# Edge convolutions of a graph network: a group of source rows taken with the node rows as weights, 12 rows of tiles gathered

## The edit

Each turn gathers 12 tiles and takes four, which are one whole group. For it the node rows are stationary (two loads a node tile, one for each half) and 512 one-hot columns move, so that the product comes out transposed and is accumulated in the bank which the group's scan reads. The attribute matmul of that group comes last and closes the sum. The evacuation by ScalarE, its buffers and the transposing matmuls of that group are gone. The messages of the gathered groups have three banks, the taken group three others; attributes and masks are loaded four groups ahead instead of three. An unused buffer of 1120 bytes a partition is placed behind the ring of one-hots.

```diff
--- before.py
+++ after.py
@@ -62,14 +62,15 @@
 GW = GT * ET
 IT = 16
 N_IT = NE_T // IT
-FROM_POOL = 11
+FROM_POOL = 12
 RESULTS_BEFORE = {0: (0, 1), 2: (2,), 4: (3,), 7: (4,)}
 CHUNKS = tuple(range(3 * h, 3 * h + 3) for h in range(7)) + (range(21, 25),)
 NC = len(CHUNKS)
 SLOTS = (0, 3, 6, 9)
 RING = 13
-ACCS = 4
-AHEAD = 3
+ACCS = 3
+AHEAD = 4
+PAST_RING = 1120
 EARLY = 2 * FROM_POOL
 STATES_EARLY = 1
 BACK_AT = -(-4 * N // 32) * 32
@@ -166,6 +167,7 @@
             ring_hot = s1.enter_context(nc.sbuf_tensor("conv_hot", [P, RING, (IT - FROM_POOL) * ET], F16))
             ctx["hot"] = ring_hot
             ctx["root"] = nc.alloc_sbuf_tensor_at("conv_root", [P, T, F], F32, offset=convs_at + 2 * RING * (IT - FROM_POOL) * ET - 4 * T * F)
+            s1.enter_context(nc.sbuf_tensor("past_ring", [P, PAST_RING // 2], F16))
             head = ConvHead(ctx, s1)
             head.begin("c1h", "W1_edge")
             node_product(ctx, "c1w", xs, "W1_msg", "W1_root", "b1", y16=y, parked=stored, head=head, weights=weights)
@@ -1319,37 +1321,29 @@
     idx_all = c["idx_all"]
     TAKEN = IT - FROM_POOL
     TE = TAKEN * ET
-    NB = -(-TAKEN // 2)
     last_it = N_IT - 1
     LEFT = E - (EP - GW)
     LEFT_TAKEN = E - (EP - TE)
 
-    by_dma = [list(range(g * GT, min(g * GT + GT, FROM_POOL))) for g in range(-(-FROM_POOL // GT))]
-    from_dma = [min(GT, max(0, FROM_POOL - g * GT)) for g in range(GT)]
+    by_dma = [list(range(g * GT, g * GT + GT)) for g in range(FROM_POOL // GT)]
     with ExitStack() as st:
         def sb(name, shape, dt):
             return st.enter_context(nc.sbuf_tensor(f"{tag}_{name}", shape, dt))
         rows = result.rows
         gat = rows[:, 0:2 * FROM_POOL, :].rearrange("p (k j) f -> p k j f", k=2)
 
-        def taken_rows(j, n):
-
-            k = (j // 2 * 2) % 4
-            return tak[:, j - 2:j - 2 + n, :] if k else rows[:, 2 * FROM_POOL + j - j // 4 * 2:2 * FROM_POOL + j - j // 4 * 2 + n, :]
-
         hot = c["hot"]
         scanned = sb("scanned", [F, 2, GW], F32)
         back = sb("back", [ET, 2, GT * F], F32)
         attr = sb("attr", [AE, AHEAD, GW], F16)
         mk = sb("mask", [F, AHEAD, GW], BF16)
-        tak = sb("evacuated", [ET, 2, 2 * F], F16)
         need = sb("need", [1, T], I32)
         we, off = head.we, head.off
-        msg = st.enter_context(nc.psum_tensor(f"{tag}_msg", [128, 2, BANK], F32))
+        msg = st.enter_context(nc.psum_tensor(f"{tag}_msg", [128, GT - 1, BANK], F32))
         acc = st.enter_context(nc.psum_tensor(f"{tag}_taken", [128, ACCS, BANK], F32))
         tr = st.enter_context(nc.psum_tensor(f"{tag}_tr", [128, 2, BANK], F32))
-        s_zero, s_msg, s_scan, s_tr, s_back, s_hot, s_took, s_pair, s_evac = (
-            sem(f"{tag}_{n}") for n in ("zero", "msg", "scan", "tr", "back", "hot", "took", "pair", "evac"))
+        s_zero, s_msg, s_scan, s_tr, s_back, s_hot, s_took = (
+            sem(f"{tag}_{n}") for n in ("zero", "msg", "scan", "tr", "back", "hot", "took"))
         s_off = head.s_off
         s_gat = [[sem(f"{tag}_gat{k}_{g}") for g in range(len(by_dma))] for k in range(2)]
         none = rows[0:1, 2 * FROM_POOL, :].bitcast(F32) if ends else None
@@ -1360,6 +1354,10 @@
         s_ch = sem(f"{tag}_ch")
         scan_v = c["scan_d"][0:EP, :].rearrange("(g p j) f -> g p j f", j=GT, p=ET)
         halves_v = ea_d.rearrange("d h r e -> (d h r) e")
+
+        def message(i, g):
+
+            return msg[0:F, g, :] if g < GT - 1 else acc[0:F, i % ACCS, :]
 
         with nc.Block(no_gpsimd_drain=True) as block:
             @block.sync
@@ -1385,7 +1383,7 @@
                         load_group(i, g, LEFT if i == last_it and g == GT - 1 else GW)
                         if g == 1 and i + 2 < N_IT:
                             head.load_srcs(sp, i + 2, LEFT_TAKEN if i + 2 == last_it else TE)
-                sp.wait_ge(s_pair, NB * N_IT)
+                sp.wait_ge(s_took, NC * N_IT)
                 result.early(sp)
 
             @block.gpsimd
@@ -1402,7 +1400,7 @@
                     if late == 0:
                         pool.wait_ge(s_msg, (i + 1) * GT + step + 1)
                     else:
-                        pool.wait_ge(s_took, (i + 1) * (NC - 1) + 2 * step + late)
+                        pool.wait_ge(s_took, (i + 1) * NC + 2 * step + late)
 
                 def behind_first_takes(j):
 
@@ -1443,48 +1441,26 @@
             def _(pe):
                 def messages(i, g):
                     n = i * GT + g
-                    k = g % 2
+                    taken = g == GT - 1
                     pe.wait_ge(s_ea[n % AHEAD], 16 * (n // AHEAD) + 16)
-                    pe.matmul(msg[0:F, k, :], we[:, :], attr[:, n % AHEAD, :], start=True, stop=False)
-                    if from_dma[g]:
-                        pe.wait_ge(s_gat[i % 2][g], 16 * from_dma[g] * (i // 2 + 1))
-                    if from_dma[g] == 0 or (from_dma[g] < GT and i == last_it):
-                        pe.wait_ge(s_evac, NB * (i + 1))
-                    for j in range(GT):
-                        t = g * GT + j
-                        to = msg[0:F, k, j * ET:(j + 1) * ET]
-                        row = gat[:, i % 2, t, :] if t < FROM_POOL else taken_rows(t - FROM_POOL, 1)[:, 0, :]
-                        pe.matmul(to, row[:, 0:F], ident16[:, :], start=False, stop=False)
-                        last = pe.matmul(to, row[:, F:2 * F], ident16[:, :], start=False, stop=(j == GT - 1))
+                    last = pe.matmul(message(i, g), we[:, :], attr[:, n % AHEAD, :], start=not taken, stop=taken, skip_group_check=taken)
+                    if not taken:
+                        pe.wait_ge(s_gat[i % 2][g], 16 * GT * (i // 2 + 1))
+                        for j in range(GT):
+                            row, to = gat[:, i % 2, g * GT + j, :], message(i, g)[:, j * ET:(j + 1) * ET]
+                            pe.matmul(to, row[:, 0:F], ident16[:, :], start=False, stop=False)
+                            last = pe.matmul(to, row[:, F:2 * F], ident16[:, :], start=False, stop=(j == GT - 1))
                     last.then_inc(s_msg, 1)
 
                 def take(i, h):
 
                     pe.wait_ge(s_hot, i * NC + h + 1)
-                    chunk = CHUNKS[h]
                     slot = SLOTS[h % len(SLOTS)]
-
-                    def one(k, j):
-                        t = chunk[k]
-                        return pe.matmul(acc[:, (NB * i + j // 2) % ACCS, j % 2 * (2 * F):(j % 2 + 1) * (2 * F)],
-                                         hot[:, slot + k, j * ET:(j + 1) * ET], y[:, t, :],
-                                         start=(t == 0 and j % 2 == 0), stop=(t == T - 1), skip_group_check=True)
-
-                    if 0 < h < NC - 1:
-                        for k in range(len(chunk)):
-                            for j in range(TAKEN):
-                                last = one(k, j)
-                    else:
-                        for b in range(NB):
-                            if h == 0 and b > 0 and i >= 1:
-                                pe.wait_ge(s_evac, NB * (i - 1) + b)
-                            for j in range(2 * b, min(2 * b + 2, TAKEN)):
-                                for k in range(len(chunk)):
-                                    last = one(k, j)
-                            if h == NC - 1:
-                                last.then_inc(s_pair, 1)
-                    if h < NC - 1:
-                        last.then_inc(s_took, 1)
+                    for k, t in enumerate(CHUNKS[h]):
+                        for half in range(2):
+                            last = pe.matmul(message(i, GT - 1), y[:, t, half * F:(half + 1) * F], hot[:, slot + k, :],
+                                             start=(t == 0 and half == 0), stop=False, skip_group_check=True)
+                    last.then_inc(s_took, 1)
 
                 def turn_back(i, g):
                     n = i * GT + g
@@ -1524,12 +1500,8 @@
                     for h in chunks if i < N_IT else ():
                         if h == 0:
                             v.wait_ge(s_off, i + 2)
-                        if h >= len(SLOTS):
-                            v.wait_ge(s_took, i * (NC - 1) + h - len(SLOTS) + 1)
-                        elif i and h < len(SLOTS) - 1:
-                            v.wait_ge(s_took, (i - 1) * (NC - 1) + h + len(SLOTS) + 1)
-                        elif i:
-                            v.wait_ge(s_pair, i * NB)
+                        if i or h >= len(SLOTS):
+                            v.wait_ge(s_took, i * NC + h - len(SLOTS) + 1)
                         for k, t in enumerate(CHUNKS[h]):
                             last = v.tensor_scalar(hot[:, SLOTS[h % len(SLOTS)] + k, :], off[:, :], float(t * P - SRC_MID), None, ALU.is_equal)
                         last.then_inc(s_hot, 1)
@@ -1541,7 +1513,7 @@
                     v.wait_ge(s_back, n + (GT - 1))
                     v.wait_ge(s_scan, n + GT)
```

(14 more changed lines are left out.)

## The program it belongs to

```python
def _egnn_conv(x, src, dst, edge_attr, W_msg, W_edge, W_root, b):
    msg = x[src] @ W_msg + edge_attr @ W_edge
    agg = jax.ops.segment_max(msg, dst, num_segments=x.shape[0])
    agg = jnp.where(jnp.isneginf(agg), 0.0, agg)
    return agg + x @ W_root + b
...
c1 = jax.nn.leaky_relu(_egnn_conv(X, src, dst, edge_attr, W1_msg, W1_edge, W1_root, b1))
c2 = jax.nn.leaky_relu(_egnn_conv(c1, src, dst, edge_attr, W2_msg, W2_edge, W2_root, b2))
```

## The kernel as it stood

| | before |
|---|---|
| median of 3 runs | 2032.04 us |
| lowest, highest | 2032.01, 2040.99 us |
| span of the profiled execution | 2239.9 us |
| granted TensorE clock, mean | 0.965 |
| PE busy | 2018.3 us (90%) |
| DVE busy | 1244.8 us (56%) |
| POOL busy | 761.8 us (34%) |
| ACT busy | 673.7 us (30%) |
| the two convolutions in the trace | takes from 252.7, last scan at 1247.0 us |

### Profiler output for the unedited kernel

One profiled execution on the slowest core, in us unless ns is written; L12 is line 12 of the kernel. 1 busy time (PEld: TensorE's weight loads), 2 busy tenths in 40 slices (PEclk: granted clock), 3 DMA queues, 4 the chain that ended last, 5 costly groups with the idle time before them and its releaser, 6 DMA issues. The chain is left out here.

```text
span 2239.9 us, 56134 instructions
## 1 busy us (share of the span) xinstructions
PE 2018.3 (90%) x23489; PEld 1907.0 (85%) x23489; DVE 1244.8 (56%) x3485; ACT 673.7 (30%) x1939; POOL 761.8 (34%) x762
## 2 busy tenths in 40 slices
PE   4599689899998679989898799999999999999998
PEld 3589588788887568877787799999999999999988
DVE  8946466666665356666666644444444444444645
ACT  6834222222222112222222333333333333333434
POOL 2558366666666366666666300000000000000000
PEclk9999899999999789999999899999999999999999
DMA  3068445555555445555555300000000000000000
GB/s 77 1 192 223 117 120 143 141 137 142 139 144 133 107 108 138 140 133 144 139 140 135 97 2 2 2 2 2 2 2 2 2 2 2 2 2 2 2 2 23
DMA packets 157812, 170.30 MB, mean 76 GB/s; under 512 B 40369, under 2 KB 146284, under 8 KB 157557
## 3 DMA queue, kind: packets, MB, share of 16 engines
q1 hardware_dynamic: 105165, 90.68, 15.4%
q0 software_dynamic: 20464, 32.18, 7.6%
q10 hardware_dynamic: 31928, 43.84, 5.5%
HBM read 100.90 MB, written 65.69 MB: 74 GB/s over the span
## 5 line engine op out<-in xcount | busy, mean ns | idle before, releaser
L1469 PE MATMUL c_taken<-rows,conv_hot 125*128 125x192 f16 x6500 | 645.3, 252 | 97.5 <-issue 90.1
L1420 POOL DMA_INDIRECT conv_rows<-messages,idx_all x572 | 580.8, 1015 | 364.2 <-issue 129.8
L1469 PEld LDWEIGHTS c_taken<-rows,conv_hot 125*128 125x128 f16 x6500 | 546.5, 100 | 160.9 <-issue 150.1
L1720 PE MATMUL l_ps<-rows,counts 125*128 125x192 f16 x5625 | 466.2, 246 | 0.0
L1720 PEld LDWEIGHTS l_ps<-rows,counts 125*128 125x128 f16 x5625 | 464.1, 98 | 0.0
L1534 DVE TENSOR_SCALAR conv_hot<-head_offset_srcs 125x640 f16<-125x640 f16 x1300 | 348.4, 327 | 184.5 <-DMA c_mask<-segment_mask 69.3
L1720 PE MATMUL l_ps<-conv_rows,counts 125*128 125x192 f16 x5000 | 414.0, 246 | 0.8 <-DVE conv_rows L1865 0.8
L1720 PEld LDWEIGHTS l_ps<-conv_rows,counts 125*128 125x128 f16 x5000 | 412.6, 98 | 1.0 <-DVE conv_rows L1865 1.0
L1544 DVE TENSOR_TENSOR_SCAN c_scanned<-c_mask,c_scanned,c_msg 96x512 f32<-96x512 bf16 x208 | 265.1, 1274 | 173.2 <-remote 81.7
L1856 DVE SCALAR_TENSOR_TENSOR l_uf<-l_ps,l_cf,l_wide 125x96 f32<-125x96 f32 x400 | 127.3, 318 | 318.5 <-ACT l_wide L1791 318.5
L1597 ACT ACTIVATE c_back<-c_tr 128x384 f32<-128x384 f32 x208 | 101.9, 490 | 507.4 <-PE c_tr L1493 190.7
(11 more groups left out here) (297 smaller groups left out, 1772.6 us busy)
## 6 DMA issues: line engine op xcount, KB each, us to landing
running_max<-c_back ACTq DMA_DIRECT2D x208, 192.0 KB
c_attr<-attr_halves SPq DMA_DIRECT2D x206, 128.0 KB
c_mask<-segment_mask SPq DMA_DIRECT2D x206, 96.0 KB
conv_rows<-messages,idx_all POOLq DMA_INDIRECT x572
head_srcs<-sources SPq DMA_DIRECT2D x50, 160.0 KB
l0a_raw<-in_ea_t SPq DMA_DIRECT2D x50, 132.8 KB, 3.2
attr_halves<-l0a_hi SPq DMA_DIRECT2D x50, 132.8 KB, 3.3
attr_halves<-l0a_lo SPq DMA_DIRECT2D x50, 132.8 KB, 3.3
```

The source lines that it names most:

```text
L1420: pool.indirect_dma_start(out=gat[:, i % 2, j, :], out_offset=None, in_=c["y_d"], in_offset=bass.IndirectOffsetOnAxis(ap=idx_all[:, i * IT ...
L1469: return pe.matmul(acc[:, (NB * i + j // 2) % ACCS, j % 2 * (2 * F):(j % 2 + 1) * (2 * F)], hot[:, slot + k, j * ET:(j + 1) * ET], y[:, t, :],
L1720: return pe.matmul(ps[:, bank, at_col:at_col + 2 * F], at[:, k, t * P:t * P + 128], u[hop % 2][:, k, :], start=(k == 0 and at_col == 0), s ...
```

## On the chip

The kernel now needs 3.4% more time.

| | before | after |
|---|---|---|
| median | 2032.03 us (4 runs) | 2102.2 us (4 runs) |
| lowest, highest | 2030.18, 2040.99 us | 2101.09, 2102.86 us |
| ratio after to before | | 1.034, 95% interval 1.0318 to 1.0361 |
| span of the profiled execution | 2239.9 us; traced again 2027.3 us | 2101.1 us |

The change makes the kernel 70 us slower.

A forecast was written before the change was run, and what follows sets the result against it. The prediction took GpSimd's 12 gathers, 15.0 us a turn undisturbed, as the new bound: 52 turns x (15.1 - 14.6) = +26 us, less a microsecond or two for early result rows. It forecast 2056 us, range 2000 to 2098.

The forecast's parts named there:

- TensorE gains nothing: TensorE's turn in the two convolutions: 14.3 us before, 14.4 us after, with 50 takes of 512 columns replacing 125.
- GpSimd becomes the bound: Gathers in the convolutions: 12 a turn instead of 11, 15.0 us against 13.75, over TensorE's turn.
- VectorE and the three evacuations do not matter: One-hots fall from 13.3 to 11.7 us a turn, below either bound; TensorE's waits for evacuations were under 7 us in all.
- The turn after, 15.1 us: Convolution turn after the change: 12 gathers 1.25 us apart need 15.0 us undisturbed; 15.1 entered the sum.
- The turn before, 14.6 us: Convolution turn before the change: TensorE's 14.3 us plus time lost to issue, say 14.6 us.
- The strongest rival: Issue gaps ahead of takes shrink, gathers under 1.2 us: turns drop 0.6 us, about 2000 us; faster by over 0.5%: 0.27.
- the +26 predicted: Loss over both convolutions: 52 turns x (15.1 - 14.6) = +26 us.
- Two more early result gathers give back a microsecond or two: Result gathers of the convolutions: two more result rows gathered early save a microsecond or two.

## Afterwards

### Why the prediction was wrong

Main cause: the twelfth gather a turn. GpSimd issues one indirect DMA at a time, each 0.94 us at best and 0.98 in the mean, with 0.30 us between; 12 need 12 x 1.28 = 15.4 us a turn, where TensorE needs 14.3. Adding one small gather a turn to the old kernel, whose takes and other work stayed as they were, took it from 2030.95 to 2091.55 us, 60.6 us against the change's 70. Taking one gather a turn out of the changed kernel took it from 2102.2 to 2048.35 us. Taking one out of the old kernel changed nothing (ratio 0.9992, 0.9981 to 1.0003).

The prediction named this mechanism and the direction, and failed in the size: it put the difference of a turn at 0.5 us where it is 1.1, and it gave the stretch behind the last scans a small gain where it lost 16.6 us.

Step by step:

- **TensorE gains nothing** (14.3 us a turn before, 14.4 after): right. With 11 gathers a turn the kernel with the new takes had a turn of 14.35 us, the kernel before 14.31; a take of 512 columns came every 216 ns. The Trainium skill, page "TensorE: Matmul & The Clock Gate", section "Step-by-step: what each phase is for", puts the back-to-back gap of 512 columns at about 216 ns; the trace agrees.
- **GpSimd becomes the bound**: right. In the changed kernel it was busy for 152 of 200 us with only its 0.30 us gaps between, while TensorE was busy for 189 of them; over both convolutions TensorE waited 50.8 us for gathered rows.
- **VectorE and the three evacuations do not matter**: right as far as these runs show. The kernel before with 12 gathers and four takes in the old form keeps the evacuations, has about 2 us less work a turn for TensorE, and took 2116.53 us. VectorE's one-hots were sized from an execution that spanned 2239.9 us, 327 ns each and a fifth less after the change; in the trace that agrees with the timed runs they took 345 ns, and after the change 308, 11% less. VectorE was busy for 168 of 200 us before and 145 after, below the engine that set the turn in each.
- **The turn after, 15.1 us**: too low. I priced a gather at 1.25 us, the shortest pitch of two neighbours; 12 of them make 15.0, and the 0.1 on top had no row behind it. The page before gave the gathers a mean of 1015 ns where I took 0.94 us, a sign that the best is not the mean. In the trace after the mean is 979 ns + 0.30 = 1.28 us; the turn measured 15.4 us. A chain without slack pays the mean, not the best.
- **The turn before, 14.6 us**: too high. I added 0.3 us for TensorE's issue gaps, taken from an execution that spanned 2239.9 us where the timed runs took 2032. In a second trace of the same kernel, which spans 2027.3 us, the gaps ahead of the takes are 0.8 us in all, and a turn is 14.31 us. The strongest rival, a gain to about 2000 us, needed the same gaps in unprofiled runs too, to shrink with fewer instructions, and a gather under 1.2 us; the gaps were not there, and the kernel got slower.
- Together these two made the difference of a turn 0.5 us where it is 1.1: from each convolution's first gather to its last scan the kernel lost 32.4 and 25.9 us, 58.4 together, against the +26 predicted.
- **Two more early result gathers give back a microsecond or two**: they gave nothing back, and the stretch that they stand in grew. Result gathers fetch each node's maximum from the stored scan. The 25 of the first convolution followed one another with no space above 0.32 us in both kernels, 30.2 us from the first start to the last before and 30.6 after, so there was nothing for two more early ones to save. What counted is when the first could start. Before, GpSimd ran ahead of TensorE: its first result gather started 9 us ahead of the last scan. After, it started only 4 us ahead, and the last one ended 28 us behind that scan instead of 22.

  From the last scan of the first convolution to the first gather of the next it took 35.3 us before and 44.4 after; from the last scan of the second to the end, 988.6 and 996.0. These 9.2 and 7.4 us are the other 16.6. Of the 9.2, 5.4 are the later end of the result gathers; the other 3.8 are a longer wait behind them for the rows of the next convolution, 16.86 us instead of 13.06. In the 15 us around the last scan TensorE was busy for 4, and the clock granted was 0.50, the lower of its two levels (1.2 GHz). Over the whole stretch from that scan to the next gather the clock was 0.73, against 0.88 before; what the lower clock cost there no run isolated. In the second convolution the result gathers ended 11.6 us later behind the last scan, of which 7.4 reached the end.

Windows of after, around the scan that starts at 658.69 us and from it to the next gather, then of before from its last scan to the next gather (length, busy us of PE, PEld, DVE, ACT, POOL, granted clock, DMA share, GB/s):

```profile
655.00:670.00 15.00, 3.96 (x21) 2.80 (x22) 2.55 (x2) 1.47 (x3) 11.34 (x13) 0.50 0.29 79
```

```profile
658.69:703.13 44.44, 26.07 (x193) 22.81 (x194) 17.06 (x45) 9.12 (x23) 21.33 (x23) 0.73 0.52 129
```

```profile
627.41:662.69 35.28, 23.46 (x192) 19.96 (x192) 17.16 (x45) 9.22 (x23) 17.18 (x19) 0.88 0.62 158
```

58.4 + 16.6 is 75.0 us, less 1.2 for an earlier start: the difference of the two spans, 2101.1 - 2027.3 = 73.8 (of the medians it is 70.2).

What stays open is the smaller part, 10 us of the 70 beyond what the added small gather cost, and the 15 us by which the changed kernel with one gather a turn taken out is still slower than before (2048.35 beside 2033.55 us). It goes with longer gathers: 965 ns in the mean in the kernel before (966 with one small gather more), 979 in the changed kernel, 994 in it with 11 gathers and 999 in the old form with 12. In the changed kernel with 11 gathers 572 x 29 ns = 16.6 us, about what it lost. The width of the one-hots does not decide it: 640 columns went with 965 ns, but also with 978 when a gather a turn was left out of the kernel before, and that kernel lost nothing, as GpSimd then had time to spare. The Trainium skill, page "SBUF — State Buffer", section "Who interferes with whom", says that VectorE in a two-port mode and GpSimd lock each other out of a shared pair of ports. The traces fit in part: between 400 and 600 us, the gathers above 1.1 us spent 50% of their time beside one-hots in the changed kernel with 11 gathers and 82% in the old form with 12, those below 0.96 us 36% and 22%. But in the kernel before one-hots took 49% of the short gathers' time and only one gather was above 1.1 us, so it would have to be the moment at which they meet. No run isolated this.

### What to carry to other kernels

Where two engines run within 3% of each other, as here with 14.0 and 14.3 us a turn, take the sum of each to the mean of its pieces, not to their best, and count the serial work that the off-path engine still owes at the end of the stage: its lead over the bound is spent there. A change that keeps the busiest engine even and gives one piece more to the second one loses that piece less what the second had to spare, here 1.1 of 1.28 us in each of 52 turns. And compare the span of a profile with the timed runs before any idle time in it goes into a sum: a trace 10% too long has gaps that the kernel has not.

### What was not expected of the hardware

A gather of 128 pieces of 32 bytes kept GpSimd busy for 949 ns and one of 128 rows of 384 bytes for 966, both with 0.30 us between: a piece of a twelfth of the size saved 17 ns, so in this kernel the size of the pieces hardly counts. The number of pieces was 128 throughout. Added to the old kernel, 26 small ones a convolution lengthened the stretch from first gather to last scan by 27.3 and 22.4 us and the whole by 63 us in the spans. And two executions of the same kernel differed in what TensorE did between matmuls, 240 us of issue gaps ahead of the takes in the one and 0.8 us of any idle time in the other.
